# One block for all stages, gated rows stored by partition, an output product taken in quarters, and another order in the mixer

### What does this kernel compute?

```python
def mixer(h):                        # h [4, 2048, 2048], layer-normed
    zxbcdt = h @ in_proj_w.T         # z 4096, x 4096, B 128, C 128, dt 64
    xBC = silu(causal_conv1d(xBC))   # 4 taps
    dt = softplus(dt + dt_bias)
    # per chunk of 256 tokens, 64 heads of 64:
    Y = Yd + Yo + x * D              # Yd: inside the chunk, Yo: from the state before it
    y32 = Y * silu(z)
    y = y32 * rsqrt(mean(y32 * y32, -1) + 1e-5) * norm_w     # over all 4096 columns
    return y @ out_proj_w.T

def ffn(x):                          # x [8192, 2048], layer-normed
    scores = sigmoid(x @ router_w.T)             # 16 experts
    topk_idx = top_k(scores + e_bias, 4)         # weights normalized over the 4
    routed = sum_e combine[:, e] * ((silu(x @ gate_e.T) * (x @ up_e.T)) @ down_e.T)
    shared = (silu(x @ sg.T) * (x @ su.T)) @ sd.T
    return routed + shared

x = x + mixer(layernorm(x))
x = x + ffn(layernorm(x))
```

### Which lines change?

- All three stages stand in one block; each stage function returns its five engine programs, and a block runs them one behind the other. PSUM tensors are shared under common names, and waits that the block ends had covered are now semaphore waits.
- The scratch tensor of gated rows is laid out by partition ([128, 32 x 1024] in place of [4096, 1024]), and read back in four pieces. Groups 30 and 31 are written by ScalarE straight into `ynb`.
- The first two quarters of the output weights are loaded during pass 31 and behind it, not after the last projection.
- The first four accumulations of the output product run quarter by quarter of the contraction, the four side by side; the sums of squares are taken after the second quarter.
- In the mixer TensorE, ScalarE and VectorE have another order inside a pass. The two middle spreads and the states stand in the middle of the third projection.
- At the start of the experts' loads one bank of shared weights is loaded before the last store of normalized rows and three transfers follow it, where four had stood before the last two stores.

The diff, without lines that only moved by their indentation and cut to its core:

```diff
@@ mixer: sync @@
 def store_g(j):
     sync.wait_ge(s_gw, j + 1)
-    sync.dma_start(out=scr["yn"][j * 128:(j + 1) * 128, :],
+    sync.dma_start(out=scr["yn"][:, j * TOK:(j + 1) * TOK],
                    in_=gw[j % 2][:, :]).then_inc(d_gw[j % 2], 16)
 for j in range(30):
     store_g(j)
 sync.wait_ge(s_q, len(QLIST))
-ysrc = scr["yn"][:, :].rearrange("(k p) t -> p k t", p=128)
-for b in range(2):
-    sync.wait_ge(d_gw[b], 16 * 12)
-for i in range(3):
-    sync.dma_start(out=hand["ynb"][:, 8 * i:8 * i + 8, :],
-                   in_=ysrc[:, 8 * i:8 * i + 8, :]).then_inc(hand["s_yn"][i], 16)
-store_g(30)
-store_g(31)
+for i in range(4):
+    k1 = min(8 * i + 8, 30)
+    for b in range(2):
+        sync.wait_ge(d_gw[b], 16 * (k1 // 2))
+    sync.dma_start(out=hand["ynb"][:, 8 * i:k1, :].rearrange("p k t -> p (k t)"),
+                   in_=scr["yn"][:, 8 * i * TOK:k1 * TOK]).then_inc(hand["s_yn"][i], 16)
@@ mixer: gpsimd @@
 for i in range(1, 32):
+    if i == 31:
+        gpsimd.wait_ge(s_q, NQ[("z29", 3)] + 1)
+        load_w2(gpsimd, din, hand, 0, (0,))
...
+gpsimd.wait_ge(s_q, NQ[("z30", 3)] + 1)
+load_w2(gpsimd, din, hand, 0, (1,))
 gpsimd.wait_ge(s_q, len(QLIST))
-load_w2(gpsimd, din, hand, 0, (0, 1, 2))
+load_w2(gpsimd, din, hand, 0, (2,))
 add_square(30)
 gpsimd.wait_ge(s_sl, taps[("x31", 1)] + 1)
 load_w2(gpsimd, din, hand, 0, (3,))
 add_square(31)
@@ mixer: tensor @@
-            if j < 32:
-                x_transposes(j, 0)
             if i < 32:
                 proj(f"x{i}", 1)
             if j < 32:
-                x_transposes(j, 1)
+                x_transposes(j, 0)
                 spread(j, 0)
                 spread(j, 1)
-            if i < 32:
-                proj(f"x{i}", 2, lambda: spread(j, 2))
-                spread(j, 3)
-                states(j)
+                x_transposes(j, 1)
+            def middle():
+                spread(j, 2)
+                spread(j, 3)
+                states(j)
+            if i < 32:
+                proj(f"x{i}", 2, middle)
                 proj(f"x{i}", 3, lambda: spread(j, 4))
                 spread(j, 5)
                 proj(f"z{i}", 2)
                 proj(f"z{i}", 3)
@@ mixer: scalar; gate_out(j) split into gate_square(j) (Square) and gate_out(j) (Copy) @@
         evict(f"x{i}", 0)
-        gate_out(i - 2)
         evict(f"x{i}", 1)
-        tap(f"x{i}", 0)
         decay(j, 0)
         decay(j, 1)
-        evict(f"x{i}", 2)
+        tap(f"x{i}", 0)
         decay(j, 2)
+        gate_square(i - 2)
         decay(j, 3)
+        evict(f"x{i}", 2)
         decay_exp(j)
+        decay(j, 4)
         evict(f"x{i}", 3)
-        decay(j, 4)
         decay(j, 5)
-        conv_silu(f"x{i}", 0)
+        tap(f"x{i}", 1)
         state_cast(j)
-        tap(f"x{i}", 1)
         evict(f"z{i}", 2)
-        conv_silu(f"x{i}", 1)
+        gate_out(i - 2)
+        conv_silu(f"x{i}", 0)
         evict(f"z{i}", 3)
+        conv_silu(f"x{i}", 1)
@@ mixer: vector; gate(j, hf) is the last multiply of y_steps(j, hf) @@
-        y_steps(i - 2, 0)
-        y_steps(i - 2, 1)
+        gate(i - 2, 0, y_steps(i - 2, 0))
+        m = y_steps(i - 2, 1)
         scaled(xddp, pT[0], ddT[:, 0:8, :], j)
         scaled(xdd, pT[1], ddT[:, 8:16, :], j)
+        gate(i - 2, 1, m)
         scaled(xdt, pT[1], dtT, j)
         conv(f"x{i}", 0)
+        state_steps(j)
         vector.tensor_mul(M[:, :, :], M[:, :, :], ...)
-        state_steps(j)
         conv(f"x{i}", 1)
@@ output product: sync @@
+store(6)
 sync.wait_ge(s_mm, 32)
 sync.wait_ge(hand["s_ps"], 16 * 18)
-for j in range(3):
-    sync.dma_start(out=PG[:, j, :], in_=wc[3][:, 8192 * j:8192 * j + 8192])
-sync.dma_start(out=PD[:, :, :], in_=wc[3][:, 24576:36864])
-store(6)
-store(7)
+bank(0)
+store(7)
+bank(1)
+bank(2)
+sync.dma_start(out=PD[:, :, :], in_=wc[3][:, 24576:36864])
@@ output product: tensor @@
-for g in range(32):
+tensor.wait_ge(hand["s_qe"], len(QLIST))
+tensor.wait_ge(hand["s_st"], 32)
+for q in range(4):
+    tensor.wait_ge(s_w2[0][q], 16)
+    tensor.wait_ge(s_yn[q], 16)
+    if q == 3:
+        tensor.wait_ge(hand["s_gw"], 32)
+    for g in range(4):
+        for kc in range(8 * q, 8 * q + 8):
+            mm = tensor.matmul(pm[g], ynb[:, kc, g * 128:(g + 1) * 128],
+                               w2[0][:, kc, :], start=(kc == 0), stop=(kc == 31))
+        if q == 3:
+            mm.then_inc(s_mm, 1)
+    if q == 1:
+        hand["square_sums"]()
+for g in range(4, 32):
@@ build @@
-    mixer(...)
-    out_proj_ln2(...)
-    experts(...)
+    stages = [mixer(...), out_proj_ln2(...), experts(...)]
+    with nc.Block() as B:
+        def pe(tensor):
+            for stage in stages:
+                stage[2](tensor)
+        B.tensor(pe)
+        ...                              # the other four engines alike
```

More of the change, by code:

```diff
@@ new lines, in mixer, with cc_of, acc_half @@
+    for j in range(1, 32):
+        for hf in range(2):
+            taps[(f"x{j}", hf)] = len(taps)
+    freed = {("x0", 0): 1, ("C", 1): 2, ("x0", 1): 3, ("x1", 0): 4, ("x1", 1): 5}
+    for j in range(2, 32):
+        for hf in range(2):
+            freed[(f"x{j}", hf)] = taps[(f"x{j - 1}", hf)] + 1
+    def cc_of(k):
+        return 32 if k == "B" else 33 if k == "C" else int(k[1:])
+    def acc_half(k, hf):
+        h = 0 if k == "C" else hf
+        return acc[:, h * 1024:(h + 1) * 1024]
@@ new lines, in pool, with load_w, add_square @@
+    def pool(gpsimd):
+        gpsimd.memset(accq[:, :], 0.0).then_inc(s_ac, 1)
+        gpsimd.wait_ge(s_xf[0], 16)
+        gpsimd.dma_start(out=wdt[:, :, :].rearrange("p k m -> p (k m)"), in_=din["w1dt"][:, :]
+                         ).then_inc(s_wdt, 16)
+        def load_w(n):
+            if n >= 6:
+                k = WNAMES[n - 6]
+                gpsimd.wait_ge(s_q, NQ[(k, 3)] + 1)
+            gpsimd.dma_start(out=wt[n % 6][:, :, :].rearrange("p k m -> p (k m)"),
+                             in_=din["w1p"][n * 128:(n + 1) * 128, :]).then_inc(s_wt[n % 6], 16)
+        for n in (0, 2, 1, 3, 4, 5):
+            load_w(n)
+        gpsimd.wait_ge(s_xnD, 7)
+        for part in PRECAST[0:NPRO]:
+            precast(gpsimd, din, wc, hand, part)
+        def add_square(j):
+            gpsimd.wait_ge(s_sq, j + 1)
+            gpsimd.wait_ge(s_ac, j + 1)
+            gpsimd.tensor_add(accq[:, :], accq[:, :], g2[:, :]).then_inc(s_ac, 1)
+        for i in range(1, 32):
+            if i == 31:
+                gpsimd.wait_ge(s_q, NQ[("z29", 3)] + 1)
+                load_w2(gpsimd, din, hand, 0, (0,))
+            for half in range(2):
+                if i + 1 < 32:
+                    load_w(2 + half + 2 * (i + 1))
+                for part in PRECAST[NPRO + (2 * (i - 1) + half) * NPP:
+                                    NPRO + (2 * i - 1 + half) * NPP]:
+                    precast(gpsimd, din, wc, hand, part)
+            if i >= 2:
+                add_square(i - 2)
+        gpsimd.wait_ge(s_q, NQ[("z30", 3)] + 1)
+        load_w2(gpsimd, din, hand, 0, (1,))
+        gpsimd.wait_ge(s_q, len(QLIST))
+        load_w2(gpsimd, din, hand, 0, (2,))
+        add_square(30)
+        gpsimd.wait_ge(s_sl, taps[("x31", 1)] + 1)
+        load_w2(gpsimd, din, hand, 0, (3,))
+        add_square(31)
@@ new lines, in out_proj_ln2, with sp, store, bank @@
+    pm = [hand["pq"][0][:, :], hand["pq"][1][:, :], hand["pS"][:, 0:512], hand["pS"][:, 512:1024]]
+    pt = hand["pT"]
+    def sp(sync):
+        sync.wait_ge(hand["s_cst"], hand["n_cst"])
+        sync.dma_start(out=hand["ebB"][:, :], in_=din["ebias"][0:1, :].to_broadcast([128, NE])
+                       ).then_inc(hand["s_eb"], 16)
+        def store(tt):
+            sync.wait_ge(s_x2, 25 + tt)
+            sync.dma_start(out=out_hbm[tt * 128:(tt + 1) * 128, :],
+                           in_=x2sb[:, tt, :]).then_inc(s_x2d, 16)
+            sync.wait_ge(s_xn, tt + 1)
+            sync.dma_start(out=xl_scr[tt * 128:(tt + 1) * 128, 0:1024],
+                           in_=xn[tt % 2][:, :].bitcast(F32)).then_inc(s_xs[tt % 2], 16)
+        sync.wait_ge(hand["s_S"], 32)
+        for g in range(32):
+            og, tt = g // 8, g % 8
+            if g >= 2:
+                sync.wait_ge(s_x2, g - 1)
+            sync.dma_start(out=xres[g % 2][:, :],
+                           in_=din["xin"][TOK + tt * 128:TOK + (tt + 1) * 128, og * 512:(og + 1) * 512]
+                           ).then_inc(s_xr[g % 2], 16)
+            if g >= 26:
+                store(g - 26)
+        def bank(j):
+            sync.dma_start(out=PG[:, j, :], in_=wc[3][:, 8192 * j:8192 * j + 8192]
+                           ).then_inc(hand["d_GS"][j], 16)
+        store(6)
+        sync.wait_ge(s_mm, 32)
+        sync.wait_ge(hand["s_ps"], 16 * 18)
+        bank(0)
+        store(7)
+        bank(1)
+        bank(2)
+        sync.dma_start(out=PD[:, :, :].rearrange("p k o -> p (k o)"), in_=wc[3][:, 24576:36864]).then_inc(hand["d_GS"][3], 16)
```

(205 more changed lines are left out.)

2073 lines of the change are left out of this document (914 added, 1159 removed).

### What did one profiled run look like?

The page is one execution under the profiler, slowest core; times in us unless marked ns, Lnnn a source line. Parts: engine busy times, 40 slices in busy tenths (PEclk is TensorE's granted clock), DMA queues, the critical chain, the costliest instruction groups (busy, mean ns, idle before and its releaser), DMA issues.

```text
span 2847.9 us, 35583 instructions; the slowest of 8 cores (2780.2 to 2847.9 us)
## 1 busy us (share of the span) xinstructions
PE 2153.7 (76%) x11962; PEld 1027.1 (36%) x11962; DVE 1067.5 (37%) x1992; ACT 973.7 (34%) x1612; POOL 527.1 (19%) x557
## 2 busy tenths in 40 slices
PE   2778888888888887399957967495737593797795
PEld 1334444344344443144423433142313241343342
DVE  4567667667666666222325211021101020121121
ACT  2556666666675676200110111021101020121121
POOL 0102111211211211100001212131212131232230
PEclk9889999999999999599979988697878797898897
DMA  7799998788788785977758699969999979949857
GB/s 188 150 116 126 129 121 114 109 114 114 107 115 115 106 114 81 179 130 117 210 193 176 153 200 194 203 151 200 189 203 188 193 161 199 193 89 188 187 94 157
DMA packets 113599, 432.07 MB, mean 152 GB/s; under 512 B 32320, under 2 KB 49088, under 8 KB 94080
## 3 DMA queue, kind: packets, MB, share of 16 engines
q0 software_dynamic: 91136, 363.50, 75.3%
q1 hardware_dynamic: 22288, 66.30, 7.3%
HBM read 1016.36 MB, written 156.31 MB: 412 GB/s over the span
## 4 chain that ended last, share of the span: by engine, by line
PE 29%; DMA 20%; another core or an unknown queue 5%; issue 2%; DVE 1%; POOL 0%; SPq 0%; DVEq 0%; ACT 0%; POOLq 0%; ACTq 0%
DMA PD<-wdn,g_wrb 17%; PE pgu L1346 11%; PE pd L1409 9%; PE pm L1051 8%; DMA out<-yb,idxS 2%; DMA xl_scr<-xn 1%; PE ptf L1371 1%; DVE yb L1518 1%; PE ph L1357 0%; DMA ynb<-yn_scr 0%; POOL out L1286 0%; PE pt L1037 0%; DVE xg L1673 0%; DVE yb L1516 0%
## 5 line engine op out<-in xcount | busy, mean ns | idle before, releaser
L429 PE MATMUL pq<-xln,wt 128*128 128x512 bf16 x3184 | 734.9, 383 | 18.7 <-ACT sz L622 16.7
L1346 PE MATMUL pgu<-PG,xTm 128*128 128x512 bf16 x2256 | 543.0, 389 | 59.9 <-DMA PG<-wgb,g_wrb 40.2
L1409 PE MATMUL pd<-PD,hTm 128*128 128x512 bf16 x1320 | 336.5, 411 | 296.7 <-DMA PD<-wdn,g_wrb 296.4
L429 PEld LDWEIGHTS pq<-xln,wt 128*128 128x128 bf16 x3184 | 303.1, 99 | 380.2 <-issue 56.2
L1507 DVE COPY hTm<-ph 128x256 bf16<-128x256 bf16 x165 | 48.2, 292 | 754.8 <-PE ph L1357 754.6
L1346 PEld LDWEIGHTS pgu<-PG,xTm 128*128 128x128 bf16 x2256 | 216.8, 100 | 297.5 <-issue 85.2
L1409 PEld LDWEIGHTS pd<-PD,hTm 128*128 128x128 bf16 x1320 | 132.3, 104 | 451.5 <-issue 338.5
L808 DVE SCALAR_TENSOR_TENSOR acc<-raw,cw,acc 128x1024 f32<-128x1024 bf16 x192 | 246.5, 1284 | 122.2 <-ACT acc L638 108.5
L1490 ACT ACTIVATE yb<-pd,wsel 128x1024 f32<-128x1024 f32 x47 | 52.4, 1114 | 541.5 <-PE pd L1409 541.5
L381 POOL TENSOR_TENSOR accq<-accq,g 128x1024 f32<-128x1024 f32 x32 | 75.1, 2346 | 808.6 <-ACT g L686 808.6
L1286 POOL DMA_INDIRECT out<-yb,g_rt x47 | 75.5, 1606 | 765.0 <-DVE yb L1518 320.2
(11 more groups left out here) (217 smaller groups left out, 2457.2 us busy)
## 6 DMA issues: line engine op xcount, KB each, us to landing
wc<-wga POOLq DMA_DIRECT2D x128, 512.0 KB, 23.1
wt<-w1p POOLq DMA_DIRECT2D x66, 512.0 KB, 19.8
xf<-xin SPq DMA_DIRECT2D x16, 1024.0 KB, 5.5
wc<-wsx POOLq DMA_DIRECT2D x18, 512.0 KB, 50.2
yn_scr<-gw SPq DMA_DIRECT2D x32, 256.0 KB, 2.2
ynb<-yn_scr SPq DMA_DIRECT2D x4, 2048.0 KB, 23.0
g_xln2f<-w2t POOLq DMA_DIRECT2D x8, 1024.0 KB, 27.3
xres<-xin SPq DMA_DIRECT2D x32, 256.0 KB, 5.6
```

The source lines that it names most:

```text
L429: mm = tensor.matmul(pq[q % 2][0:m, 0:b - a], w[:, kc, 0:m], xln[:, kc, a:b], start=(kc == 0), stop=(kc == KC - 1))
L1346: mm = tensor.matmul(pgu[(3 * i + j) % 2][:, :], src[:, kc, :], PG[P][:, j, 512 * kc:512 * kc + 512], start=(kc == 0), stop=(kc == KC - 1))
L1409: mm = tensor.matmul(pd[db // 2][:, (db % 2) * 512:(db % 2) * 512 + 512], hT[i % 2][:, kc, :], PD[P][:, kc, db * 512:db * 512 + 512], star ...
```

### How fast was the old version?

| what | value |
|---|---|
| median of 3 runs | 2830.8 us (2827.83 to 2847.45) |
| the profiled execution, its own time | 2850.52 us |
| its span on the slowest core (core 0) | 2847.9 us |
| spans of the 8 cores | 2780.2 to 2847.9 us |
| TensorE busy (matmul) | 2153.7 us, 76% |
| VectorE busy | 1067.5 us, 37% |
| ScalarE busy | 973.7 us, 34% |
| GpSimd busy | 527.1 us, 19% |
| projections of the mixer (L429) | 734.9 us of TensorE |
| output product (L1051) | 116.5 + 111.6 us of TensorE |

### Faster or slower?

Run time went down by 5.8%.

The kernel after the change takes 2667.32 us (median of 4 runs, 2662.86 to 2668.81), the kernel before 2832.01 us in the same comparison: ratio 0.942, 95% interval 0.9402 to 0.9439, so it is 5.8% faster, about 165 us. (One correction to the description of the kernel before: the experts' stage runs 55 tiles, 8 of the shared expert and 47 of the routed ones, not 39; no number of the prediction used it.)

A forecast was written before the change was run, and what follows sets the result against it. The prediction took TensorE to bound the steady mixer and weight transfers the later experts. Savings of 80 + 30 + 22 = 132 us off 2830.8, of which a part may be lost, led to 2705 us, range 2655 to 2775 us.

The forecast's parts named there:

- The bound: Steady mixer: TensorE is the busiest engine and stands 4.5 us a unit for ScalarE's decay factors, VectorE's t and the gate's eviction.
- First term: Mixer's passes: wait for R and half the wait for t vanish, 3.2 us a unit less about 0.6; 80 us over 31 units.
- The charge of 0.6 us: Mixer's passes: about 0.6 us a unit taken off the expected saving for waits that the new order makes.
- Second term: Output product at the mixer's end: two weight quarters loaded earlier and the product begun by quarters, 30 us saved.
- Third term: Start of the experts: last store of normalized rows lands in 10 us, not 38.26, behind fewer bank loads; 22 us saved.
- The doubt about the DMA engines: Mixer, 200 to 600 us: DMA engines at 0.90, 27.7 us a unit against 28.2 expected, so part may be lost.
- The way to slower: Mixer: later transposes delay states, copies and M; TensorE stands 2 us more a unit, later savings eaten: 2873 us; slower 0.04.

### Why the direction was right, and where the sizes were wrong

**The main cause of the measured outcome.** The kernel got 165 us (5.8%) faster mainly because ScalarE's list in the mixer's passes has another order: the first decay factors R now come ahead of the gate's square and of the tap (the first step of the convolution), and the second tap ahead of the first SiLU. With the mixer lists of TensorE, ScalarE and VectorE put back, and all else of the change kept, the time was 2792.7 us, 0.9848 of the kernel before; with ScalarE's list alone new beside it, it was 2683.6 us, 0.9471. That is 107 us, about two thirds of the gain. In 750 us of passes TensorE stood 61.5 us for R and 32.0 us for t, which VectorE takes out of PSUM, in the first of these runs and for neither in the second. Which move within ScalarE's list brings how much was not tried. The other two lists bring the mixer's part to 121 us. The remaining 43 us, measured as that 0.9848, come from what is not order: the single block, the new scratch layout, the quarters and the transfers' order, which were not tried one by one.

How it works for R can be read in one pass. A spread is TensorE's product into PSUM that ScalarE turns into R; the next spread waits until R has been taken out. Before the change (core 0), in order of time:

```profile
526.85 1.06 ACT L686 ACTIVATE g<-gf 128x1024 f32<-128x1024 f32 x1 [3.93 <-DVE gf L852]
527.81 1.13 ACT L689 ACTIVATE gw<-gf,nrm_s 128x1024 bf16<-128x1024 f32 x1
528.85 0.58 ACT L628 ACTIVATE raw<-pq 128x512 bf16<-128x512 f32 x1
529.58 1.24 ACT L638 ACTIVATE acc<-raw,cb,cw 128x1024 f32<-128x1024 bf16 x1
530.73 1.12 ACT L663 ACTIVATE R<-pYd,acsT 128x128 f32<-128x128 f32 x4
...
531.99 0.38 PE L457 MATMUL pYd<-a,hot 96*128 96x512 bf16 x1 [2.54 <-ACT R L663]
```

After the change (core 1):

```profile
523.86 0.60 ACT L629 ACTIVATE raw<-pq 128x512 bf16<-128x512 f32 x1 [3.47 <-PE pq L427]
523.99 0.15 PEld L455 LDWEIGHTS pY<-a,hot 96*128 96x128 bf16 x2
...
524.58 2.19 ACT L664 ACTIVATE R<-pY,acsT 128x128 f32<-128x128 f32 x8
...
526.60 1.29 ACT L639 ACTIVATE acc<-raw,cb,cw 128x1024 f32<-128x1024 bf16 x1
526.65 0.63 PE L455 MATMUL pY<-a,hot 96*128 96x512 bf16 x2
```

Before, ScalarE stood 3.93 us for the gate, then ran the square, the gated rows, an eviction and a tap, and only then R; TensorE stood 2.54 us. After, R starts 0.6 us after the spreads that feed it begin, and TensorE's next spread carries no wait. ScalarE's busy time hardly changed over the whole kernel (973.7 and 970.9 us), and between 200 and 600 us it was busy for 265 of 400 us before: it was not short of time, it was standing in the wrong place. The Trainium skill, "Perfetto Trace Analysis", section "Tensor Engine Instruction (MATMUL, LD_WEIGHTS)", says that the queues of ScalarE and VectorE are strictly first in, first out. The trace agrees: while ScalarE stood 3.93 us, nothing behind the square in its list was run.

**The bound.** The prediction said that TensorE bounds a steady pass and that its 4.5 us of standing are what can be won. That held: after the change TensorE is busy for 399.65 of 400 us (200 to 600 us). A pass gained slightly more than the 4.5 us, 4.9 us, since TensorE's busy time in a pass fell too, from 26.3 to 25.9 us (341.98 and 399.65 of 400 us, in passes of 30.8 and 25.9 us).

**First term, the mixer's passes, mis-sized: 80 us expected, 137.2 us measured on core 1 and 145.3 on core 0 up to the last projection (121 us of the kernel's time by the ratios).** It took the wait for R as gone, half of the wait for t, nothing of the 0.5 us for the gate's eviction, and charged 0.6 us a pass for new waits: 2.6 us a pass. Measured were 30.8 - 25.9 = 4.9 us a pass. The wait for t went wholly. The trace suggests how: the second tap now stands ahead of the SiLU in ScalarE's list, and VectorE, which had waited 108.5 us for taps over the kernel before it could add them up and go on to t, now waits 8.1 us. The new waits never came to TensorE: ScalarE and VectorE have slack, and the pass's waits now point at TensorE. The charge of 0.6 us had no row to rest on.

**Second term, the output product, mis-sized: 30 us expected, 12.5 us measured on core 1 and 15.7 on core 0.** The estimate fits the kernel with everything new but the mixer's order: there the stretch from the last projection to the router's product gained 33.8 us on core 1. With the fast mixer the product starts even earlier (22.9 us after the last projection, against 59.5 before), but then TensorE stands 25.9 us for the second quarter of output weights. So the first term took from the second. The step that failed is that the terms were added as if independent: the prefetch was put into a stretch in which the DMA engines had been nearly free before the change, and which the change itself fills (a share of 0.16 before, 1.02 and 1.05 after). Before, core 0, whose last projection starts at 1129.6 us:

```profile
1100.00:1120.00 20.00, 15.63 (x106) 8.03 (x107) 16.38 (x17) 10.84 (x25) 2.35 (x1) 1.00 0.16 34
```

After, core 1, whose last projection starts at 990.4 us:

```profile
960.00:980.00 20.00, 19.24 (x130) 9.62 (x129) 15.83 (x18) 13.54 (x27) 0.48 (x1) 1.00 1.02 130
980.00:1000.00 20.00, 15.61 (x96) 7.33 (x95) 18.95 (x31) 15.88 (x28) 4.48 (x3) 0.91 1.05 139
```

The wait grows with the mixer's pace: 0 us with the three old lists, 12.9 us with ScalarE's list alone new, 25.9 us with all three (core 1). With eight casts of expert weights moved out of the last two passes the wait was gone, but a load of one residual tile took 38.76 us later on, this stretch gained only 5.7 us more, and the time was 2677.8 us, no better. That the second quarter came late because of the casts is thereby shown; whether they delay it in their queue or in the DMA engines is not.

**Third term, the start of the experts: 22 us expected, 12.1 us measured on core 1 and 23.8 on core 0.** The mechanism was right: the last store of normalized rows now delays VectorE by 12.2 us in place of 34.6 on core 1, and by 8.6 in place of 38.9 on core 0, near the 10 us that were taken for it. Waits for the bank loads, which now stand behind the store, gave TensorE 5.8 + 6.8 us back on core 1 and 5.1 + 4.4 on core 0. With the cores 12 us apart, two profiles don't say whether the size was right.

**The doubt about the DMA engines, wrong in how the share was read.** The prediction took 0.90 of 30.8 us as 27.7 us of DMA work in a pass, hardly under the 28.2 us that it expected of a pass, and so saw part of the gain at risk. The pass went to 25.9 us, under the 27.7. The window from 200 to 600 us held a backlog: in its first half the share was 1.00 and a weight load landed after 25.0 us (median), in its second half 0.81 and 14.2 us. Between 600 and 1000 us it was 0.80:

```profile
600.00:1000.00 400.00, 342.02 (x2070) 161.31 (x2069) 267.95 (x429) 263.33 (x443) 71.63 (x91) 0.99 0.80 112
```

That is 24.6 us a pass; after the change it is 1.01 of 25.9, 26.2 us. So the engines did end up full, and TensorE waits 5.0 us in 750 for weights. To name them as a doubt was right; they took their toll at the next stage.

**The way to slower** (2873 us) supposed that transposes one projection later make states and copies late. With all three lists new TensorE has no such wait, though VectorE's copies do wait 52.6 us in 750 for the transposes. Lateness of this kind does cost time in another mix: with ScalarE's list old and the other two new the kernel takes 2974.5 us, since the gate's second product stands behind copies that wait for the later transposes, and everything behind the gate's square in ScalarE's list waits for it (158.4 us in 800, core 0).

### What carries over to other kernels?

When a busy engine waits for one that has idle time, look at what stands ahead of the awaited operation in the idle engine's list: an operation that waits for something late, and that nobody needs soon, belongs behind those that feed the bottleneck. Lists of several engines are one design; change them together, and don't keep half of a new order, as ScalarE's old list beside two new ones cost about 305 us against the full change (ratios 1.0496 and 0.942). And before adding up gains of neighbouring stages, ask what the first gain does to the queue that the second relies on: here full DMA engines took back about 21 us (33.8 us gained with the old mixer, 12.5 with the new one), and with part of their load moved to a later stage the kernel was no faster.

### What did the runs show of the hardware?

VectorE's additions of the convolution and GpSimd's addition of squares run at the same time in the new order, and both got longer: three taps of VectorE take 5.96 us with GpSimd's addition beside them and 4.06 us without, in one pass of the kernel after (core 1):

```profile
502.68 5.96 DVE L816 SCALAR_TENSOR_TENSOR acc<-raw,cw,acc 128x1024 f32<-128x1024 bf16 x3
...
504.38 3.17 POOL L375 TENSOR_TENSOR accq<-accq,g 128x1024 f32<-128x1024 f32 x1 [19.36 <-PE pq L427]
...
512.77 4.06 DVE L816 SCALAR_TENSOR_TENSOR acc<-raw,cw,acc 128x1024 f32<-128x1024 bf16 x3
```

Over the kernel the mean went from 1284 to 1580 ns for the taps and from 2346 to 3116 ns for the addition of squares. That explains VectorE's and GpSimd's higher busy time (1067.5 to 1119.2 us, 527.1 to 552.1 us); no cost of it is seen, since between 200 and 950 us TensorE waits for neither. The Trainium skill, "SBUF — State Buffer", section "SBUF: two separate sides", says that VectorE instructions with two SBUF inputs and GpSimd instructions that read SBUF take one shared pair of ports in turn, each for its whole length. The trace comes near it: the taps read `raw` and `acc`, both in SBUF, and both works are done 5.96 us after the taps begin, where strictly in turn they would take 4.06 + 2.35 = 6.41 us. So at most 0.45 us of them ran side by side, where the section of the Trainium skill has none; before, the addition ran beside VectorE's scaled copies, which have one input in PSUM, and took 2.35 us.

A transfer's landing time, too, depends on what is queued: between 600 and 950 us on core 1, a 512 KB weight load took 9.9 us (median) before and 41.5 us after, though a pass asks for the same bytes. Before and after (transfer, queue, number, size, median us from issue to landing):

```profile
wt<-w1p POOLq DMA_DIRECT2D x22, 512.0 KB, 9.9
...
wt<-w1p POOLq DMA_DIRECT2D x26, 512.0 KB, 41.5
```

With six buffers of weights nearly all of it was hidden: TensorE waited 5.0 us in 750 for weights.
